# A graph layer's tail merged in three parts of blocks, with two of three blocks combined on TensorE

### What does this kernel compute?

```python
e = leaky_relu(a_src[src] + a_dst[dst], negative_slope=0.2)      # 131072 edges and one loop per node
ee = exp(e - segment_max(e, dst)[dst])
alpha = ee / (segment_sum(ee, dst)[dst] + 1e-16)
agg = segment_sum(h[src] * alpha[:, :, None], dst).reshape(M, 16) + b_gat
scores = layernorm(agg, gamma, beta).reshape(M, HEADS, NUM_EXPERTS).mean(1)
topk_s, topk_i = top_k(scores, 2)
w = softmax(topk_s)
for ei in range(4):
    g = where(topk_i == ei, w, 0.0).sum(-1)
    out = out + g[..., None] * (gelu(x @ W1[ei] + b1[ei]) @ W2[ei] + b2[ei])
```

### What was edited?

The 49 blocks form three parts (10, 18 and 21 blocks; the 12 kept blocks are in the last). Each part has its own semaphore for its end rows and is merged by itself, with the same operations on fewer columns; the rank of the four scores is now counted with two comparisons of all pairs. In each part every third block is combined on VectorE as before. The others go to TensorE: ScalarE makes four diagonal matrices of a block's gates, TensorE adds identity times x and the four diagonals times the expert results in PSUM, and ScalarE copies the sum out. ScalarE's exponentials and square root for the next part stand between those blocks, at the places of MERGE_LEFT. The reload ring has 13 buffers, 12 of them loaded early (8 before). One of the two operations for a carry's one-hot matrix goes to ScalarE (Sign).

```diff
-Y_RING = 8
+Y_RING, Y_EARLY = 13, 12
+DIAGS, MIX_BANKS = 3, 4
+MERGE_LEFT = ((1, 0, 0), (4, 2, 0))
+PARTS = ((0, 10), (10, 28), (28, NB))
+BY_DVE = [[t for i, t in enumerate(part) if i % 3 == 0] for part in COMBINE]
+BY_PE = [[t for i, t in enumerate(part) if i % 3] for part in COMBINE]
...
 # SyncE
-                        for n in range(Y_RING):
+                        for n in range(Y_EARLY):
                             load_y(n)
...
+            for n in range(Y_EARLY, Y_RING):
+                load_y(n)
+            for t in sum(COMBINE, []):
+                if t in SCALED:
+                    sp.wait_ge(scaled_out, SCALED.index(t) + 1)
+                else:
+                    sp.wait_ge(mixed_out, MIXED.index(t) + 1)
                 sp.dma_start(io["out"][t * P:t * P + rows_, :], nodes(x_sb, t)[0:rows_, :]).then_inc(out_stored, 16)
-                if t + Y_RING < STORED:
-                    load_y(t + Y_RING)
+                if t < STORED and RELOADED.index(t) + Y_RING < STORED:
+                    load_y(RELOADED.index(t) + Y_RING)
...
 # GpSimd
-            for b in range(NB):
-                gather(erow[:, b * ROW:(b + 1) * ROW], out_d, endrow_i[:, b:b + 1], end_in)
+            for p, (a, b) in enumerate(PARTS):
+                for t in range(a, b):
+                    gather(erow[:, t * ROW:(t + 1) * ROW], out_d, endrow_i[:, t:t + 1], end_in[p])
...
 # VectorE
-                do(V.tensor_scalar(oh1u[b % 2], iota_f[:], firstb[:, b:b + 1], None, ALU.is_ge))
-                V.scalar_tensor_tensor(oh1[b % 4], iota_f[:], nextb[:, b:b + 1], oh1u[b % 2], ALU.is_lt, ALU.mult
+                dve.wait_ge(sign_ready, b + 1)
+                V.scalar_tensor_tensor(oh1[b % 4], iota_f[:], nextb[:, b:b + 1], oh1u[b % 4], ALU.is_lt, ALU.is_equal
                                        ).then_inc(oh1_ready, 1)
...
-            for e in range(NE):
-                for j in range(NE):
-                    if j != e:
-                        do(V.tensor_tensor(st2, den3[:, :, j], den3[:, :, e], ALU.is_ge if j < e else ALU.is_gt))
-                        do(V.tensor_tensor(rank[:, :, e], rank[:, :, e], st2, ALU.add))
+                st.did(V.tensor_tensor(above, other, mine, ALU.is_gt))
+                do(V.tensor_tensor(equal, other, mine, ALU.is_equal))
+                do(V.tensor_tensor(t3[:, h1], t3[:, h1], before.rearrange("p (a r) -> p a r", a=1).broadcast_to(
+                    (P, n, HW)), ALU.mult))
+                do(V.tensor_tensor(num_, num_, t16_, ALU.add))
+                do(V.tensor_reduce(mm_.rearrange("p (t e) -> p t e", e=NE), above, AX.X, ALU.add))
...
-            for t in COMBINE:
+            dve.wait_ge(carried, NB)
+            for p in range(len(PARTS)):
+                merge(p)
+                for t in BY_DVE[p]:
+                    combine(t)
...
 # ScalarE
+            def make_diag(i):
+                t = MIXED[i]
+                if i >= DIAGS:
+                    act.wait_ge(mix_psum, i - DIAGS + 1)
+                for e in range(NE):
+                    ins = A(diag[i % DIAGS][:, e * P:(e + 1) * P], ident[:], ACT.Copy,
+                            scale=gate[:, t * NE + e:t * NE + e + 1])
+                ins.then_inc(diag_ready, 1)
+
+            def evict_mix(i):
+                act.wait_ge(mix_psum, i + 1)
+                A(nodes(x_sb, MIXED[i]), ps[:, i % MIX_BANKS, 0:D], ACT.Copy).then_inc(mixed_out, 1)
...
+            for p, part in enumerate(BY_PE):
+                act.wait_ge(gates_ready, p + 1)
+                make_diag(i)
+                for k in range(len(part)):
+                    if k + 1 < len(part):
+                        make_diag(i + 1)
+                    evict_mix(i)
+                    i += 1
+                    left = len(part) - 1 - k
+                    if p + 1 < len(PARTS):
+                        if left == MERGE_LEFT[p][0]:
+                            merge_exps(p + 1)
+                        if left == MERGE_LEFT[p][1]:
+                            merge_deviation(p + 1)
+                        if left == MERGE_LEFT[p][2]:
+                            gate_exps(p + 1)
...
 # TensorE
+            def mix(i):
...
+                if i >= MIX_BANKS:
+                    pe.wait_ge(mixed_out, i - MIX_BANKS + 1)
+                out = ps[:, i % MIX_BANKS, 0:D]
+                pe.wait_ge(diag_ready, i + 1)
+                M(out, ident[:], nodes(x_sb, t), start=True, stop=False)
+                for e in range(NE):
+                    ins = M(out, diag[i % DIAGS][:, e * P:(e + 1) * P], y[:, e * D:(e + 1) * D], start=False,
+                            stop=(e == NE - 1))
+                ins.then_inc(mix_psum, 1)
```

More of the change, by code:

```diff
@@ L76 @@
 STORED = NB - KEPT
-Y_RING = 8
+Y_RING, Y_EARLY = 13, 12
+DIAGS, MIX_BANKS = 3, 4
+MERGE_LEFT = ((1, 0, 0), (4, 2, 0))
 CONSTS = QD + 1 + 5 + 11 + P // HEAD
-COMBINE = [t for i in range(STORED) for t in ([i] if i % 3 != 2 or STORED + i // 3 >= NB else [i, STORED + i // 3])]
-assert sorted(COMBINE) == list(range(NB))
+PARTS = ((0, 10), (10, 28), (28, NB))
+_late = [t for i in range(NB - PARTS[2][0]) for t in ((STORED + i, PARTS[2][0] + i) if i < STORED - PARTS[2][0] else (STORED + i,))
+         if t < NB]
+COMBINE = (list(range(PARTS[0][1])), list(range(*PARTS[1])), _late)
+BY_DVE = [[t for i, t in enumerate(part) if i % 3 == 0] for part in COMBINE]
+BY_PE = [[t for i, t in enumerate(part) if i % 3] for part in COMBINE]
+MIXED = sum(BY_PE, [])
+SCALED = sum(BY_DVE, [])
+RELOADED = [t for t in sum(COMBINE, []) if t < STORED]
+assert sorted(sum(COMBINE, [])) == list(range(NB))
 class Carve:
@@ L278, in layer @@
         t16 = in_e.take(NB * HW)
+        diag = [in_e.take(NE * P) for _ in range(DIAGS)]
         assert in_e.at <= w_at
@@ L282, in layer @@
         st1, st2 = in_f.take(NB), in_f.take(NB)
+        before = in_f.take(NE * NE)
         oh1 = [in_f.take(P) for _ in range(4)]
-        oh1u = [in_f.take(P) for _ in range(2)]
+        past_first = in_f.take(NB)
         assert in_f.at <= lasting.at
@@ L290, in layer @@
         t_t, m_t, n_t, g_t, e_t = (in_g.take(P) for _ in range(5))
+        oh1u = [in_g.take(P) for _ in range(4)]
         ps = ctx.enter_context(nc.psum_tensor("ps", [P, 8, BANK], F32))
@@ L300, in layer @@
         x_pad, zeros_set, zeros_in = sem("x_pad"), sem("zeros_set"), sem("zeros_in")
-        x_in = [sem(f"x_in{j}") for j in range(NB // XG)]
+        x_in = [sem(f"blocks_in{j}") for j in range(NB // XG)]
         wk_in, att_in, wp_in, wg_in, small_in, b1_in, bp_in = (sem(n) for n in (
@@ L336, in layer @@
         chunk_z, chunk_e, chunk_done = sem("chunk_z"), sem("chunk_e"), sem("chunk_done")
-        end_in = sem("end_in")
+        end_in = [sem(f"end_in{k}") for k in range(len(PARTS))]
         lo_spread, made_oh_ready, made_psum, made_taken = (sem(n) for n in (
@@ L342, in layer @@
                              "ctab_ready", "oh1_ready", "carried"))
-        merge_z, merge_e, gvar, gstd, gate_z, gate_e, combined = (sem(n) for n in (
-            "merge_z", "merge_e", "gvar", "gstd", "gate_z", "gate_e", "combined"))
-        back_in = [sem(f"back_in{k}") for k in range(Y_RING)]
+        merge_sent, merge_back, gates_ready = (sem(n) for n in ("merge_sent", "merge_back", "gates_ready"))
+        past_ready, sign_ready = sem("past_ready"), sem("sign_ready")
+        scaled_out, diag_ready, mix_psum, mixed_out = (sem(n) for n in ("scaled_out", "diag_ready", "mix_psum", "mixed_out"))
+        back_in = x_in + [sem(f"back_in{k}") for k in range(Y_RING - len(x_in))]
+        back_from = [16] * (len(x_in) - 1) + [32] + [0] * (Y_RING - len(x_in))
         out_stored = sem("out_stored")
@@ L457, in load_y @@
             def load_y(n):
-                sp.dma_start(y_back[n % Y_RING], y_d[n * P:(n + 1) * P, :]).then_inc(back_in[n % Y_RING], 16)
+                t = RELOADED[n]
+                sp.dma_start(y_back[n % Y_RING], y_d[t * P:(t + 1) * P, :]).then_inc(back_in[n % Y_RING], 16)
             sp.wait_ge(scattered, 16 * NB)
@@ L478, in _ @@
             assert u == NB
-            for i, t in enumerate(COMBINE):
-                sp.wait_ge(combined, i + 1)
+            for n in range(Y_EARLY, Y_RING):
[5 more added lines that the diff above has]
+                    sp.wait_ge(mixed_out, MIXED.index(t) + 1)
                 rows_ = P if t < NB - 1 else TAIL
                 sp.dma_start(io["out"][t * P:t * P + rows_, :], nodes(x_sb, t)[0:rows_, :]).then_inc(out_stored, 16)
-                if t + Y_RING < STORED:
-                    load_y(t + Y_RING)
+                if t < STORED and RELOADED.index(t) + Y_RING < STORED:
+                    load_y(RELOADED.index(t) + Y_RING)
             sp.wait_ge(out_stored, 16 * NB)
@@ L1042, in carry_onehot @@
             def carry_onehot(b):
+                dve.wait_ge(sign_ready, b + 1)
                 if b >= 4:
                     dve.wait_ge(carried, b - 3)
```

(144 more changed lines are left out.)

### Where does the old version spend its time?

The page is one execution under the profiler, slowest core; times in us unless marked ns, Lnnn a source line. Parts: engine busy times, 40 slices in busy tenths (PEclk is TensorE's granted clock), DMA queues, the critical chain, the costliest instruction groups (busy, mean ns, idle before and its releaser), DMA issues.

```text
span 2851.2 us, 34308 instructions
## 1 busy us (share of the span) xinstructions
PE 2056.8 (72%) x9985; PEld 1568.2 (55%) x9985; DVE 2100.4 (74%) x4430; ACT 858.4 (30%) x2385; POOL 1813.2 (64%) x1799
## 2 busy tenths in 40 slices
PE   0774777877777676676659998999999999995400
PEld 0332444555544454454439887777777777774300
DVE  8588777777877777777774577777766777765679
ACT  4641333333333333333345232222222222221000
POOL 0000777777777776766637777777777777777510
PEclk9986788888887999999976999999999999997555
DMA  5331333333333333333351122222222221112136
GB/s 170 123 106 46 99 102 102 106 103 108 106 105 103 109 108 103 106 105 105 102 193 28 39 53 45 46 52 46 45 45 45 64 48 23 23 23 80 19 93 212
DMA packets 149592, 238.20 MB, mean 84 GB/s; under 512 B 44008, under 2 KB 109276, under 8 KB 149152
## 3 DMA queue, kind: packets, MB, share of 16 engines
q0 software_dynamic: 69728, 120.10, 17.9%
q1 hardware_dynamic: 79680, 115.90, 12.1%
HBM read 175.39 MB, written 60.45 MB: 83 GB/s over the span
## 4 chain that ended last, share of the span: by engine, by line
POOL 40%; DVE 20%; issue 17%; PE 14%; DMA 6%; ACT 3%; ACTq 1%; DVEq 0%; POOLq 0%
POOL work L531 37%; DMA work<-messages,work 6%; PE ps L1431 6%; PE ps L1370 5%; DVE work L703 4%; DVE x_sb L1165 3%; DVE acc L588 3%; DVE acc L589 2%; POOL first_target_terms L548 2%; ACT acc L1264 1%; PE ps L1498 1%; PE ps L1383 1%; ACT acc L1194 1%; DVE x_sb L754 1%; ACTq L1270 1%
## 5 line engine op out<-in xcount | busy, mean ns | idle before, releaser
L531 POOL DMA_INDIRECT work<-messages,work x832 | 885.8, 1065 | 566.9 <-DVE signal_word L689 276.2
L531 POOL DMA_INDIRECT work<-gat_rows,work x832 | 819.6, 985 | 253.5 <-issue 253.5
L1431 PE MATMUL ps<-work 128*128 128x256 f32 x1664 | 557.9, 440 | 158.6 <-DMA work<-messages,work 113.6
L1264 ACT ACTIVATE acc<-work 128x256 f32 x832 | 346.6, 417 | 792.1 <-DVE work L703 722.9
L703 DVE SCALAR_TENSOR_TENSOR work<-work,ps 128x256 f32<-128x256 f32 x831 | 396.6, 477 | 250.8 <-PE ps L1431 226.1
L1431 PEld LDWEIGHTS ps<-work 128*128 128x128 f32 x1664 | 310.3, 211 | 316.6 <-DMA work<-messages,work 211.1
L1370 PEld LDWEIGHTS ps<-acc,work 128*128 128x128 f32 x3136 | 399.5, 200 | 55.0 <-issue 7.9
L1328 ACT ACTIVATE work<-ps,b_col 128x128 f32<-128x128 f32 x784 | 224.1, 369 | 656.7 <-PE ps L1370 656.5
L1370 PE MATMUL ps<-acc,work 128*128 128x128 f32 x3136 | 399.0, 283 | 0.0
L1576 PE MATMUL ps<-work 128*128 128x256 f32 x1568 | 371.7, 380 | 0.8 <-ACT work L1328 0.8
L1601 PE MATMUL ps<-hrow,work 128*128 128x400 f32 (+1 forms) x768 | 302.5, 514 | 79.5 <-DVE work L1004 79.5
(11 more groups left out here) (282 smaller groups left out, 2285.4 us busy)
## 6 DMA issues: line engine op xcount, KB each, us to landing
experts_out<-work SPq DMA_DIRECT2D x37, 512.0 KB, 2.7
work<-experts_out SPq DMA_DIRECT2D x37, 512.0 KB, 4.9
work<-messages,work POOLq DMA_INDIRECT x832, 2.8
work<-gat_rows,work POOLq DMA_INDIRECT x832
work<-x_n_t SPq DMA_DIRECT2D x98, 128.0 KB, 2.2
running_sums<-work SPq DMA_DIRECT2D x16, 768.0 KB, 4.6
x_n_t<-acc SPq DMA_DIRECT2D x49, 128.0 KB, 1.8
messages<-acc SPq DMA_DIRECT2D x49, 128.0 KB, 1.7
```

Source lines behind the costliest of these rows:

```text
L531: gp.indirect_dma_start(out=dest, out_offset=None, in_=table, in_offset=bass.IndirectOffsetOnAxis(ap=column, axis=0)).then_inc(arrived, 16)
L1264: A(acc[:, bass.ds(at, D)], run[n % R_RING], ACT.Copy).then_inc(conv_kept, 1)
L1431: M(ps[:, 5 + n % BANKS, 0:D], oh[n // G % 2][:, n % G * P:(n % G + 1) * P], rows[n % ROWS_RING], start=True, stop=True).then_inc(conv_psu ...
```

### How fast was the old version?

| what | value |
|---|---|
| time, median of 3 runs | 2860.32 us (2854.43 to 2862.56) |
| the profiled execution | 2852.98 us, span 2851.2 us |
| busy in the span: PE, DVE, ACT, POOL | 72%, 74%, 30%, 64% |
| granted TensorE clock, mean of the span | 0.878 |
| HBM read, written | 175.39 MB, 60.45 MB |

### Faster or slower?

Change in run time: -1.7%.

With the change the kernel takes 2807.6 us (median of 4 runs, 2806.62 to 2811.98); before it took 2857.38 us (4 runs, 2852.48 to 2862.56). The ratio is 0.9829, with a 95% interval of 0.9806 to 0.9851: 49.8 us faster.

A forecast was written before the change was run, and what follows sets the result against it. VectorE was taken to bound the last 160 us; chaining merges, TensorE's blocks at about 2.3 us and cold starts ended at 2814, 37 us less than 2851, which on the measured 2860 gave 2822 us, range 2804 to 2842.

The forecast's parts named there:

- merging part 0 can start when the carry matmuls end, at 2691.4: Start of the tail: the first part's merge begins at 2691.4 while GpSimd still fetches, giving gates of part 0 at 2706.
- The strongest way to slower: Tail: clock stays at 0.50, a block costs 4.5 us, the 32 blocks 144 us, time about 2880; slower had chance 0.04.
- the sum: Tail's chain: gates 0 at 2706, TensorE to 2724, gates 1 2737, TensorE 2767, gates 2 2775, TensorE 2811, end 2814.
- DMA has room: Reloads in the tail: spread over more time than before, so DMA was given no cost of its own.
- short stall for the same reason: Before gates 2 at 2775: the next merge's exponentials stand behind TensorE's blocks on ScalarE; no separate size given.

### Why was the prediction right, and which step missed?

The forecast was 2822 us, faster, with 2804 to 2842; 2807.6 us was measured. The way was right and the size short: a tail 37 us shorter was forecast, and it is 47.4 us shorter. (The tail runs from TensorE's first transposition of the last running sums to the end of the span, 197.1 us before and 149.7 after.) Of the 14.4 us by which the forecast lay too high, 10.2 are in the tail and 2.9 in the kernel before, whose median of 2860.32 us became 2857.38 with a fourth run. (37 us off 2860 is 2823 and not 2822, a slip of 1 us.)

The main cause is two gains of like size that hardly get in each other's way. With the three parts, the shorter carries and the shorter rank, but all blocks combined on VectorE, the tail was 21.6 us shorter than before; with TensorE's 32 blocks and the merge in one piece, 22.2 us shorter; together they are 47.4 us. (By the medians it is 21.2, 18.2 and 49.8 us.) The first lies in the 27.82 us for which the whole merge stood waiting for end rows, the second in the 92.8 us for which VectorE was busy with 196 multiply-adds, of which it kept a third.

Point by point, in us after the tail's first transposition:

| step | forecast | measured | difference |
|---|---|---|---|
| carry matmuls end | 37.3 | 27.6 | -9.7 |
| gates of part 0 | 51.9 | 40.7 | -11.2 |
| TensorE ends part 0 (6 blocks) | 69.9 | 58.2 | -11.7 |
| gates of part 1 | 82.9 | 71.4 | -11.5 |
| TensorE ends part 1 (12 blocks) | 112.9 | 108.2 | -4.7 |
| gates of part 2 | 120.9 | 111.5 | -9.4 |
| TensorE ends part 2 (14 blocks) | 156.9 | 145.1 | -11.8 |
| end | 159.9 | 149.7 | -10.2 |

The missed step is the first: "merging part 0 can start when the carry matmuls end, at 2691.4". That end was taken from the trace of before, although the change takes one of VectorE's two operations per block out of the very loop that feeds those matmuls. The window of the carries before (length, then busy us and count of PE, PEld, DVE, ACT and POOL, granted clock, DMA share, GB/s) shows how VectorE set their pace:

```profile
2662.00:2691.40 29.40, 28.45 (x98) 24.11 (x98) 27.01 (x92) 0.00 (x0) 22.39 (x24) 0.50 0.10 11
```

And after:

```profile
2667.00:2688.00 21.00, 21.00 (x98) 20.94 (x98) 16.75 (x51) 16.49 (x41) 16.12 (x17) 0.50 0.10 11
```

VectorE was busy 27.0 of 29.4 us; after, it has 16.8 of 21.0 and TensorE's weight loads fill the stretch. This 8 to 10 us had been slack, hidden under the 27.82 us wait for end rows; with the merge started early the carries became the first link of the chain. With both operations back on VectorE the carries took 29.50 us and the kernel 2817.7 us, 10.1 us more by the medians and 7.1 us more in the tail. That is most of the 10.2 us by which the forecast was too long.

The steps on TensorE came close. A block on TensorE takes 2.16 us at full clock (2.3 forecast). The granted clock did stand at 0.50 at each restart and rise under the blocks: in parts 0 and 1 the first block takes 4.4 us and the second 2.95, so a restart costs 3.0 us where some 2 were put down; in part 2 it is 1.8. The Trainium skill, "TensorE: Matmul & The Clock Gate", What's actually happening, puts it as "the default state is throttled, and activity releases the throttle"; the trace agrees for the blocks, with 0.50 at 2703 to 2706 us and 1.00 at 2709 to 2718, but the carry matmuls filled 21 us and stayed at 0.50. The strongest way to slower, a tail that stays at 0.50, did not come about.

That the next exponentials stand behind TensorE's blocks on ScalarE was forecast as a delay, and is one: VectorE waits 6.74 and 5.25 us for them. With the exponentials two blocks earlier the tail was 7.7 us shorter. From gates to gates the sizes came out partly by luck, as two errors cancelled. Without their longer waits the three merges took 13.1, 16.1 and 17.0 us, where 15, 20 and 20 were put down. VectorE's waits were longer: 6.74 us before the gates of part 1, where the sum leaves 3, and 5.25 and 2.04 us for ScalarE and 3.94 for a reload before those of part 2, where it leaves 6. So the gates of part 1 came 30.7 us after those of part 0 (31 forecast), and those of part 2 another 40.1 us later (38 forecast).

"DMA has room, since the reloads are spread over more time than before" did not hold. Before, 29 reloads of expert results were issued evenly from 2755 to 2828 us; after, 24 were issued in two bursts, from 2703 to 2721 and from 2734 to 2757. The DMA share was 0.98 at 2741 to 2760, and VectorE waited 3.94 us for a reload in part 1. It cost nothing here, as VectorE then waited for ScalarE in any case. With the exponentials two blocks earlier the wait for a reload was 4.08 us and only 0.73 us of waiting for them followed, so there it stands on VectorE's path.

What the forecast put at nothing is a stall of TensorE at the end of part 1; its "short stall for the same reason" was one of the gates. ScalarE's timeline after shows it (L1419 is the square root, L1431 a block's diagonals):

```profile
2758.79 1.28 ACT L1419 ACT_TABLE_LOAD   x1
2762.59 0.22 ACT L1419 ACTIVATE work<-work 128x21 f32<-128x21 f32 x1 [2.51 <-DVE work L1176]
2762.71 1.26 ACT L1431 ACTIVATE work<-ident,gate 128x128 f32<-128x128 f32 x4
```

In ScalarE's program the third merge's square root stands ahead of the diagonals of part 1's last block, and it waited for VectorE until 2762.59. So those diagonals came late, TensorE idled 3.61 us, and that block ran alone at half clock, then 4.70 us of idling followed. From its gates to its last block on TensorE part 1 took 36.8 us where 30 were put down.

### What carries over to other kernels?

When a change removes a long wait, everything that was hidden under the wait becomes the path: look up what else in the change speeds that up, and price it from the engine that paces it, not from its old end. A merge that is cut into parts pays when its inputs arrive one by one for longer than the extra small operations cost: here three merges took some 46 us where one of all blocks took 30.0, but that one first waited 38.91 us for its rows. When one engine serves two chains, the place of the shared operations in its program can be worth more than their duration: in each of two parts, three exponentials that take 0.6 us together were moved by two blocks, and the last gates came 8.9 us earlier.

### What did the runs show of the hardware?

A switch of ScalarE's tables took about 1.3 us. ScalarE's timeline after, at the third gates:

```profile
2768.76 0.38 ACT L1437 ACTIVATE x_sb<-ps 128x256 f32<-128x256 f32 x1 [4.52 <-PE ps L1752]
2769.16 1.28 ACT L1424 ACT_TABLE_LOAD   x1
2770.45 0.27 ACT L1424 ACTIVATE work<-work 128x84 f32<-128x84 f32 x1
```

The load begins 0.02 us after the eviction ends and the exponential 0.01 us after the load, so the switch costs about 1.3 us in all. The Trainium skill, "ScalarE: Activation LUTs", What ACT_TABLE_LOAD costs, gives about 1283 ns for the load and about 1380 ns for a drain; the load agrees at 1.28 us, and no drain of that length stands beside it here. The three exponentials between TensorE's blocks show no load before them (at 2716.87 they start 0.28 us after the start of an eviction): only the square root and the exponential after it do.

The carry matmuls kept TensorE without a gap for 21 us and the clock stood at 0.50 all the while; the blocks' matmuls, as dense in time, had 1.00 from 2709 to 2718 us. A busy engine in the profile is not yet one at full clock.
